# New places for the attention stage's steps in the queues of four engines

### Which function is being tuned?

```python
x = x + attention(layernorm(x))        # 16 heads of 16, ALiBi bias, causal
x = x + context_ffn(layernorm(x))      # ctx as gate, up and down weights of 4 experts, chosen by token id
h = layernorm(x)
probs = softmax(h @ gate_w.T)          # 64 experts
w, idx = top_k(probs, 8)
x = x + sum over the 8 of w * (silu(h @ g_e.T) * (h @ u_e.T)) @ w2_e.T
```

### What does the change do?

Only numbers change in the three tables of places; the work stays the same. In the last batch `yb_1` now stands ahead of `tx3_0`, `ta_1` ahead of `yb_0`, and `wo_1` ahead of `tx2_0` in TensorE's list.

```diff
 AT = {
-    "ln1_0": -21, "n1_0": -20.25, "ln1_1": -18.25, "n1_1": -18, "tx": -17.25, "q": -14, "k": -12.75, "v": -3, "to0": 7.5, "to1": 11.25,
-    "to2": 15.5, "to3": 19, "tao_0": 19.75, "wo_0": 20.25, "ln2_0": 21.25, "n2_0": 22, "tx2_0": 23, "za_0": 24.25, "zb_0": 25.25,
-    "a_0": 25.75, "ta_0": 27, "ya_0": 28, "yb_0": 29, "ln3_0": 29.25, "n3_0": 30, "tx3_0": 31.25, "lg_0": 31.75, "top_0": 32.25,
-    "pick_0": 33.5, "cum_0": 34, "slot_0": 34.25, "scatter_0": 38, "tao_1": 21.75, "wo_1": 23.5, "ln2_1": 23.75, "n2_1": 24, "tx2_1": 25.25,
-    "za_1": 26.25, "zb_1": 27, "a_1": 27.75, "ta_1": 29, "ya_1": 30.25, "yb_1": 31, "ln3_1": 31, "n3_1": 32.25, "tx3_1": 33, "lg_1": 34.25,
-    "top_1": 34.75, "pick_1": 35.25, "cum_1": 36.25, "slot_1": 36.5, "scatter_1": 43,
+    "ln1_0": -20, "n1_0": -18.5, "ln1_1": -19, "n1_1": -18, "tx": -17.75, "q": -14, "k": -13, "v": -3, "to0": 8, "to1": 11.75, "to2": 15.5,
+    "to3": 19, "tao_0": 19.25, "wo_0": 20.25, "ln2_0": 22, "n2_0": 22, "tx2_0": 23.25, "za_0": 24.25, "zb_0": 25.25, "a_0": 25.5, "ta_0": 27,
+    "ya_0": 28.25, "yb_0": 29, "ln3_0": 29, "n3_0": 30, "tx3_0": 31.25, "lg_0": 31.5, "top_0": 32, "pick_0": 34, "cum_0": 33.75,
+    "slot_0": 34.25, "scatter_0": 38, "tao_1": 21.25, "wo_1": 23.25, "ln2_1": 23.5, "n2_1": 23.25, "tx2_1": 25, "za_1": 26.25, "zb_1": 27.25,
+    "a_1": 27.75, "ta_1": 29, "ya_1": 30.25, "yb_1": 31, "ln3_1": 31.25, "n3_1": 32.25, "tx3_1": 33, "lg_1": 34.25, "top_1": 34.75,
+    "pick_1": 35.75, "cum_1": 36, "slot_1": 36.25, "scatter_1": 41.75,
 }
 LAST = {
-    "n2_0": 22.5, "tx2_0": 23.75, "za_0": 31.5, "zb_0": 34.25, "a_0": 36, "ta_0": 36.5, "ya_0": 42, "yb_0": 47.5, "ln3_0": 49.5, "n3_0": 56.5,
-    "tx3_0": 61.75, "lg_0": 62.5, "top_0": 64.75, "pick_0": 68.25, "cum_0": 71.75, "slot_0": 70, "scatter_0": 72.25, "tao_1": 22.75,
-    "wo_1": 23.75, "ln2_1": 24.25, "n2_1": 28.75, "tx2_1": 34.25, "za_1": 36, "zb_1": 37, "a_1": 41.75, "ta_1": 48.25, "ya_1": 60.25,
-    "yb_1": 61.75, "ln3_1": 61.75, "n3_1": 66.75, "tx3_1": 69.25, "lg_1": 71.75, "top_1": 70, "pick_1": 72.25, "cum_1": 73.25, "slot_1": 76,
-    "scatter_1": 79.75, "n1_0": -19.25, "wo_0": 22, "ln2_0": 23.5, "tao_0": 19, "to1": 14, "ln1_0": -23, "to0": 7.75, "to2": 14.5,
-    "tx": -17.75,
+    "n2_0": 23, "tx2_0": 25.75, "za_0": 30.5, "zb_0": 41.5, "a_0": 44.5, "ta_0": 45.25, "ya_0": 46.75, "yb_0": 65.75, "ln3_0": 65.75,
+    "n3_0": 69.5, "tx3_0": 73.5, "lg_0": 78.5, "top_0": 80.75, "pick_0": 88, "cum_0": 99.75, "slot_0": 89.25, "scatter_0": 88.5,
+    "tao_1": 19.5, "wo_1": 23.75, "ln2_1": 24, "n2_1": 28, "tx2_1": 38.5, "za_1": 44.25, "zb_1": 45.75, "a_1": 46.5, "ta_1": 52.5,
+    "ya_1": 65.75, "yb_1": 71.25, "ln3_1": 76.5, "n3_1": 82.25, "tx3_1": 89.25, "lg_1": 109, "top_1": 93, "pick_1": 103.5, "cum_1": 111,
+    "slot_1": 120, "scatter_1": 117.5, "n1_0": -20.25, "wo_0": 20.5, "ln2_0": 23.25, "tao_0": 19.25, "to1": 13.75, "ln1_0": -22.75,
+    "to0": 11.75, "to2": 15.5, "tx": -17.75, "q": -14.25, "to3": 18.5, "ln1_1": -18.5,
 }
 BEHIND = {
     "pe": {},
-    "act": {"ta": -0.5, "top": -0.25, "zb": 0.25, "tao": 0.25, "tx": -0.25},
-    "dve": {"n2": 1, "v": 1.25, "a": 0.25, "ya": 0.25, "to0": 0.75, "ln1": -0.25, "slot": -0.25, "za": 0.25},
+    "act": {"ta": -0.5, "top": -0.25, "zb": 0.5, "tao": -0.25, "tx": -0.25, "q": 0.25, "tx2": 0.25},
+    "dve": {"n2": 1, "v": 1.25, "a": 0.5, "ya": 0.75, "to0": -0.25, "ln1": -0.5, "za": 0.75, "k": 1, "top": -0.25, "to2": 0.5, "pick": -0.5, "ln2": -0.25, "to1": 0.25, "ta": 0.25},
     "pool": {},
 }
```

### What does the profiler show before the change?

The page is one execution under the profiler, slowest core; times in us unless marked ns, Lnnn a source line. Parts: engine busy times, 40 slices in busy tenths (PEclk is TensorE's granted clock), DMA queues, the critical chain, the costliest instruction groups (busy, mean ns, idle before and its releaser), DMA issues.

```text
span 476.7 us, 8004 instructions
## 1 busy us (share of the span) xinstructions
PE 334.7 (70%) x2295; PEld 264.6 (55%) x2295; DVE 276.1 (58%) x1213; ACT 170.7 (36%) x563; POOL 189.6 (40%) x230
## 2 busy tenths in 40 slices
PE   1656877887789688866720489999998999993000
PEld 0534455665466555535510368988887999972000
DVE  3294654778677757775560164555564554541897
ACT  0226466446644554431020032444343444432000
POOL 3280010111275027446547143565555656653000
PEclk9959589999999769977755597999999999997555
DMA  7999200000021402149913577999999754632960
GB/s 212 402 358 350 77 1 0 2 1 1 14 102 63 146 20 99 59 131 400 411 53 115 154 252 221 364 373 386 386 365 353 237 141 133 181 128 86 428 259 33
DMA packets 47946, 89.35 MB, mean 187 GB/s; under 512 B 7303, under 2 KB 30362, under 8 KB 46880
## 3 DMA queue, kind: packets, MB, share of 16 engines
q1 hardware_dynamic: 40416, 71.52, 43.8%
q0 software_dynamic: 7488, 17.33, 9.9%
HBM read 61.55 MB, written 30.93 MB: 194 GB/s over the span
## 4 chain that ended last, share of the span: by engine, by line
PE 42%; DVE 19%; DMA 11%; issue 11%; POOL 9%; ACT 7%; SPq 0%; POOLq 0%; ACTq 0%; DVEq 0%
PE ps L833 13%; DMA picks_dram<-OB,IS 7%; PE ps L843 7%; DVE X L1150 7%; PE ps L735 5%; POOL slots_dram L530 5%; PE ps L766 4%; ACT PR L590 3%; PE ps L819 3%; DVE ps L1034 3%; PE ps L712 3%; PE ps L758 2%; PE ps L741 2%; DMA slots_dram<-RW,IX 2%; POOL RSTD L501 2%
## 5 line engine op out<-in xcount | busy, mean ns | idle before, releaser
L548 POOL DMA_INDIRECT picks_dram<-OB,IS x92 | 90.7, 986 | 80.2 <-ACT OB L647 54.1
L530 POOL DMA_INDIRECT slots_dram<-RW,IX x64 | 63.2, 988 | 25.4 <-issue 18.1
L590 ACT ACTIVATE PR<-ps,MN 128x128 f32<-128x128 f32 (+1 forms) x128 | 46.4, 423 | 62.0 <-DVE MN L1034 61.9
L1112 DVE TENSOR_TENSOR HT<-ps,SG 128x128 f32<-128x128 f32 x92 | 26.7, 290 | 68.3 <-ACT SG L639 68.3
L766 PE MATMUL ps<-C,PR 128*128 128x128 f32 x192 | 38.6, 318 | 28.9 <-ACT PR L590 28.4
L735 PE MATMUL ps<-CS,XS 128*128 128x512 f32 x192 | 54.1, 421 | 6.7 <-issue 6.5
L499 POOL TENSOR_SCALAR VE<-MV 128x1 f32<-128x1 f32 x24 | 5.8, 243 | 131.3 <-DVE MV L907 131.2
L1095 DVE COPY XRT<-ps 128x256 f32<-128x256 f32 x92 | 38.7, 420 | 27.0 <-PE ps L819 26.5
L819 PE MATMUL ps<-C,XR 128*128 128x128 f32 x184 | 36.2, 282 | 21.1 <-DMA XR<-slots_dram 20.6
L1034 DVE CUSTOM_DVE_ANT_0 ps<-ps,NB 128x128 f32<-128x128 f32 (+1 forms) x128 | 42.4, 381 | 11.5 <-PE ps L758 11.5
L766 PEld LDWEIGHTS ps<-C,PR 128*128 128x128 f32 x192 | 23.6, 157 | 44.0 <-ACT PR L590 42.9
(11 more groups left out here) (146 smaller groups left out, 580.1 us busy)
## 6 DMA issues: line engine op xcount, KB each, us to landing
WB<-in_w_all SPq DMA_DIRECT2D x45, 384.0 KB, 5.6
XR<-slots_dram SPq DMA_DIRECT2D x92, 136.0 KB, 3.9
WA<-in_w_all SPq DMA_DIRECT2D x27, 384.0 KB, 5.3
slots_dram<-ZERO SPq DMA_DIRECT2D x1, 8704.0 KB, 36.5
G<-picks_dram SPq DMA_DIRECT2D x8, 1024.0 KB, 11.8
WE<-in_w_all SPq DMA_DIRECT2D x12, 384.0 KB, 4.7
WL<-in_w_all SPq DMA_DIRECT2D x8, 384.0 KB, 10.6
picks_dram<-OB,IS POOLq DMA_INDIRECT x92
```

The costliest lines, as they stand in the source:

```text
L530: pool.indirect_dma_start(out=slots_dram, out_offset=bass.IndirectOffsetOnAxis(ap=IX[:, t, k:k + 1].bitcast(U32), axis=0), in_=RW[:, t, :] ...
L548: pool.indirect_dma_start(out=picks_dram, out_offset=bass.IndirectOffsetOnAxis(ap=IS[:, i:i + 1].bitcast(U32), axis=0), in_=OB[:, i, :], i ...
L590: act.activation(PR[:, n % 2, lo:hi], ps[:, n % GO, lo:hi], ACT.Exp, bias=MN[:, n % 4, c:c + 1], scale=-1.0).then_inc(s_ex, 1)
```

### What were the times without the change?

| | before |
|---|---|
| median of 3 runs (range) | 478.19 us (477.37 to 479.46) |
| profiled execution, own time | 478.56 us |
| profiled execution, span | 476.7 us |
| mean granted TensorE clock | 0.852 |
| PE, DVE, ACT, POOL busy | 70%, 58%, 36%, 40% |
| 209 to 245 us: span, PE, DVE, POOL busy | 36.00, 23.32, 21.45, 19.17 us |
| 245 to 267 us: span, PE, DVE, POOL busy | 22.00, 0.45, 2.78, 15.50 us |

### What was predicted before the run?

No engine is full; chains between in-order queues bound the kernel, with GpSimd's queue deciding at the end. 478.2 less 2 (last batch) and 1.5 (four batches) gives about 474.7 us, between 470.0 and 479.0.

### What happened to the run time?

The kernel now needs 2.7% less time.

The kernel went from 477.78 us (median of 4 runs, 475.52 to 479.46) to 463.61 us (4 runs, 463.48 to 467.33): ratio 0.9725, 95% interval 0.9662 to 0.9789. The profiled execution after took 463.48 us, its span is 461.6 us (476.7 before).

What follows compares the result with a forecast made beforehand.

Steps and rivals of the forecast that it cites:

- the term for this stretch: Heads' stretch: VectorE's drains go behind maxima; each batch regains a few tenths of the waits, about 1.5 us for four.
- The sum's other term: Last batch: last context product ahead of the router rows' transposes, about 2 us less before the last sixteen scatters.
- 0.5 us were charged: Last batch: first half's second product ends about 2 us later; its normalisation waited for GpSimd anyway, so about 0.5 us.
- The way to the other side: Later drains hold TensorE's product banks, or GpSimd's statistics wait grows: 1 us per batch, about 482 us; slower: chance 0.16.

### Why was the prediction wrong?

The direction was right; the size was not: 3.5 us were forecast, 14.2 us measured (477.78 to 463.61 us).

The main cause of the outcome is the new order in the stretch where the heads run. With the new places of that stretch alone in the kernel before, the time fell by 8.1 us (ratio 0.9829), and between the two main traces the stretch from the second quad's scores to the last quad's is 7.5 us shorter. The step that failed is the term for this stretch: "if each batch regains a few tenths", 1.5 us for the four batches.

One part of that gain is identified by an experiment: the drains, VectorE's pairs of instructions that take a context product out of its PSUM bank, now run behind the heads' maxima. With only VectorE's `za` and `ya` drains of batches 0 to 2 put back into the changed kernel the time rose from 463.61 to 470.58 us; 2.6 us of that are a wait that the mixture of old and new places makes and that the kernel before did not have. That leaves 4.4 us by the time, and 1.8 us by the trace from the second quad's scores to the heads' end. Six gaps between two heads, in which a drain (`za_1` or `ya_1`) had stood ahead of a maximum, show where: they shrank from between 2.66 and 3.30 us to about 2 us each, 5.1 us together. The drains put back returned 2.9 us of these; the other moves had a share in the rest.

The prediction had seen these drains move behind the maxima, but it priced them as a small share of TensorE's wait for the exponentials (28.4 us) and VectorE's wait for scores (11.5 us). A drain that stands ahead of a maximum need not leave any idle time on VectorE: in the gap of quad 11 (of 16 quads of heads, counted from 0) the engine was busy, for about 0.95 us, with work that is not urgent. It shows where the next engine waits for the maximum: ScalarE, 61.9 us before, 48.5 after, 48.2 with the new places of the heads' stretch alone, 58.3 with the drains back, 49.3 with only one set of transposes back. That wait fell by 13.4 us, more than the stretch did, so it tells the place and not the price. TensorE's wait for the exponentials went from 28.4 to 30.1 us and told nothing. An estimate was to be had from the trace before: two drains of about 0.95 us ahead of a maximum that ScalarE waited for, in each of three batches, 5.7 us, where the term allowed 1.5 for the whole stretch.

The second failure is a term left out. The prediction's sum has no term for the start. The new order of the first layer norms and of GpSimd's fills, alone, took the kernel from 476.89 to 471.78 us (ratio 0.9897); in its trace the second quad of heads comes 3.9 us earlier, and between the two main traces 2.79 us. Two things do it by the traces. Both statistics are taken before VectorE waits for GpSimd's 1/sqrt, so one round trip serves both halves. And a normalisation that took 1.71 us beside GpSimd's fills of `VA` takes 0.41 us away from them.

The sum's other term, 2 us for the last batch because its last context product goes ahead of the router rows' transposes, was right in direction, and its size was met partly by luck. That swap alone gave 1.8 us in time (ratio 0.9963, interval 0.8 to 2.8 us), but 0.9 us in its trace; another 1.1 us came with other moves in the tail, for which the sum had no gain. The whole new tail alone gave 4.4 us in time by the ratio (0.9907), 3.8 by the medians (476.89 to 473.13 us). Between the main traces the tail shrank by 4.24 us, of which 1.6 us go with the clock: two kernels with the old tail had 34.91 and 34.26 us at a granted clock of 0.82 and 0.80 where the profiled kernel before had 36.23 at 0.70. The order itself is worth about 2.5 us. The product of 2.91 us on which the term looked was one of the slow instances; in the same order it also took 1.63 us. For the first half's second product, now behind the second half's transposes, 0.5 us were charged; GpSimd's step of the normalisation that it feeds now waits 0.92 us for the statistics, where it had been held by GpSimd's own scatters.

The way to the other side, drains that hold TensorE's two product banks, did not come: TensorE's idle time ahead of the context products fell from 6.7 to 1.6 us. Nor did GpSimd's wait for the layer norms' statistics grow: it was 131.2 us in all before and 106.4 after. But the fall on TensorE is not the gain either. With one set of transposes put back in three batches, a wait of 0.93 us ahead of a product came back, and the kernel took 462.43 us, no more than the changed one: without that wait, TensorE waited 0.80 us for the next exponentials.

Not settled: what makes the rest of the heads' stretch. Part of it is located: the gaps ahead of the first heads of quads 5, 6, 9, 10 and 14 shrank by 3.0 us together (26.36 to 23.32 us), some of it at the cost of neighbouring gaps, and stayed short with the drains put back (23.28) and with the transposes put back (23.35). So neither makes it; several other steps moved there, such as the projection's transposes, which stand one head earlier, and none of them was moved by itself. Not settled either is whether the three parts overlap, since alone they add up to 3.7%, together 2.75%, within what the intervals allow.

### What carries over to other kernels?

Where engines run in-order lists, ask of each step what stands behind it in its list, not only what it waits for: a busy engine that does work nobody waits for yet is a cost that its own idle time doesn't show, and the row to look at is the idle time of the engine downstream. Bound a move by its presence on the chain of waits, one instance times its count, and take that as the most it can give: a wait that vanishes may only hand its time to the next one, as the transposes did here. And read the start as well: it belongs to no steady state, and the 3.9 us gained there by the new start alone were still there at the last quad of heads.

### What was not expected of the hardware?

One VectorE normalisation of 128x256 took 1.71 us while GpSimd cleared tiles (0.93 us for the largest), and 0.41 us where the fills of `VA` came later; all four kernels with the old start show the first, all four with the new one the second. The Trainium skill, SBUF — State Buffer, section "Who interferes with whom", says that VectorE and GpSimd share a pair of SBUF ports, that a tensor_scalar can take it in its two-port modes, and that whichever of the two issues first then blocks the other wholly. The trace of the kernel before agrees in so far as this tensor_scalar ended 0.52 us after the largest fill, little more than its own 0.41 us. The changed kernel's trace doesn't show it: a smaller fill (`ZERO`, 0.32 us) began 0.08 us ahead of the normalisation, which still took 0.41 us. No run moved the fills by themselves, so the cause is not shown.

TensorE's granted clock fell in other places from trace to trace, also where the order was the same: the same six multiplications took 2.91 us in the kernel before and 1.63 us in the kernel with the new start alone, and that stretch, unchanged, lasted 36.23 us at a clock of 0.70 and 34.91 at 0.82. TensorE had stood idle for 2.13 us and then 0.83 us ahead of the slow instance, but for 2.15 and 1.32 us ahead of the fast one, so these idle times don't tell them apart. The two durations stand as 1.8 to 1; the clock's two levels are 2.4 and 1.2 GHz. So a difference of 1 to 2 us in one stretch of two traces is no proof of an order's worth; the repeated times, and a second trace of the same order, are.
